# Two scanned recurrences over 64 chunks: a step left free for the Newton update, round 4 behind the first layer, and the check's sums on other engines

**Profile.** The page is one execution under the profiler, slowest core; times in us unless marked ns, Lnnn a source line. Parts: engine busy times, 40 slices in busy tenths (PEclk is TensorE's granted clock), DMA queues, the critical chain, the costliest instruction groups (busy, mean ns, idle before and its releaser), DMA issues.

```text
span 95.9 us, 3697 instructions; the slowest of 8 cores (93.9 to 95.9 us)
## 1 busy us (share of the span) xinstructions
PE 73.6 (77%) x1418; PEld 60.7 (63%) x1418; DVE 65.7 (68%) x293; ACT 60.4 (63%) x252; POOL 15.7 (16%) x41
## 2 busy tenths in 40 slices
PE   4689999999999999769977855979568687667110
PEld 1189899888878877558776754967456476455000
DVE  0010877547778999899738336499999999998300
ACT  6032323678886877748644357378979799799900
POOL 3000014334344333314323100000000000000000
PEclk9999999999999999999999999999999999999955
DMA  1994000000000000000000000000000000013100
GB/s 18 279 220 147 0 0 7 0 7 3 7 0 3 7 0 7 0 0 7 0 7 7 0 0 0 7 0 3 0 7 0 3 0 0 7 55 109 55 14 0
DMA packets 1604, 2.36 MB, mean 25 GB/s; under 512 B 176, under 2 KB 944, under 8 KB 1584
## 3 DMA queue, kind: packets, MB, share of 16 engines
q1 hardware_dynamic: 1584, 2.10, 7.9%
HBM read 1.58 MB, written 0.52 MB: 22 GB/s over the span
## 4 chain that ended last, share of the span: by engine, by line
PE 36%; DVE 32%; ACT 15%; issue 7%; DMA 5%; DVEq 0%; ACTq 0%
PE acc L264 18%; PE gates_bank L264 15%; DVE mixed L678 10%; DMA first_sb<-first_dram 5%; DVE gated L668 4%; DVE slopes L684 3%; DVE mixed L651 3%; ACT h L451 3%; DVE moves L702 2%; DVE mixed L641 2%; DVE h L706 2%; ACT unused_gates L502 2%; ACT unused L496 2%; ACT gates_bank L491 1%; ACT h L446 1%
## 5 line engine op out<-in xcount | busy, mean ns | idle before, releaser
L264 PE MATMUL gates_bank<-h,w1h_sb 128*64 128x128 f32 x512 | 35.3, 277 | 10.8 <-ACT h L451 6.0
L264 PEld LDWEIGHTS gates_bank<-h,w1h_sb 128*64 128x64 f32 x512 | 27.4, 137 | 15.4 <-ACT h L451 10.7
L264 PE MATMUL acc<-h,wh_flat 128*64 128x64 f32 x528 | 22.9, 230 | 2.5 <-DVE acc L630 1.8
L264 PEld LDWEIGHTS acc<-h,wh_flat 128*64 128x64 f32 x528 | 18.9, 140 | 7.0 <-ACT h L436 4.6
L678 DVE SCALAR_TENSOR_TENSOR mixed<-h,leak,gated 128x64 f32<-128x64 f32 x64 | 15.3, 284 | 0.6 <-ACT h L451 0.6
L451 ACT ACTIVATE h<-mixed 128x64 f32<-128x64 f32 x64 | 13.0, 224 | 3.4 <-DVE mixed L678 2.8
L436 ACT ACTIVATE h<-acc 128x128 f32<-128x128 f32 x30 | 8.3, 276 | 8.6 <-PE acc L264 8.1
L630 DVE COPY acc<-xw 128x128 f32<-128x128 f32 x35 | 10.2, 291 | 4.3 <-ACT h L436 3.6
L651 DVE SCALAR_TENSOR_TENSOR mixed<-h,leak,mixed 128x64 f32<-128x64 f32 x52 | 12.3, 282 | 1.0 <-ACT h L446 0.8
L491 ACT ACTIVATE gates_bank<-pre 128x256 f32<-128x256 f32 x28 | 10.7, 385 | 0.5
L641 DVE TENSOR_TENSOR mixed<-gates_bank,z 128x256 f32<-128x256 f32 x16 | 6.8, 427 | 5.5 <-ACT gates_bank L471 5.5
(11 more groups left out here) (71 smaller groups left out, 71.1 us busy)
## 6 DMA issues: line engine op xcount, KB each, us to landing
first_sb<-first_dram SPq DMA_DIRECT2D x1, 388.0 KB, 4.3
out_dram<-out_cols SPq DMA_DIRECT2D x3, 128.0 KB, 1.7
wh_flat<-wh_dram SPq DMA_DIRECT2D x1, 256.0 KB, 4.9
fourth_sb<-fourth_dram SPq DMA_DIRECT2D x1, 256.0 KB, 5.6
w1z_sb<-w1z_dram SPq DMA_DIRECT2D x1, 256.0 KB, 5.9
w1h_sb<-w1h_dram SPq DMA_DIRECT2D x1, 256.0 KB, 6.1
third_sb<-third_dram SPq DMA_DIRECT2D x1, 128.0 KB, 4.8
out_dram<-out_cols SPq DMA_DIRECT2D x2, 64.0 KB, 1.6
```

The costliest lines, as they stand in the source:

```text
L264: done = nc.tensor.matmul(out_rows[TILE * i:TILE * (i + 1)], w[:, c, o * P + TILE * i:o * P + TILE * (i + 1)], rows, start=start, stop=Fal ...
```

**Starting point.**

- time, median of 3: 97.79 us (97.38 to 98.28)
- the profiled execution: 97.82 us; span of its slowest core 95.9 us, cores 93.9 to 95.9
- TensorE, VectorE, ScalarE, GpSimd busy: 73.6, 65.7, 60.4, 15.7 us
- granted TensorE clock, core 1: full in every slice up to the last two
- chain that ended last: TensorE 36%, VectorE 32%, ScalarE 15% of the span

**Reference program.**

```python
def layer0(x, h0, Wx, Wh, b):            # x: 4 x 512 x 256
    # h = tanh(x_t @ Wx + b + h @ Wh), all h returned
def layer1(h_t, z, W, b, alpha):         # Wh, Wz = W[:, :256], W[:, 256:]
    # gate = sigmoid(h @ Wh.T + z_t @ Wz.T + b)
    # h = tanh(h * (1 - alpha) + gate * z_t), all h returned
z = x + layer0(x, cond, ...)
out = z + layer1(cond, z, ...)
```

**Modification.**

1. Round 3 of layer 1 is put one step of layer 0 later (t = 23 to 30). The Newton update of round 2 goes into the step left free, behind the copy that seeds layer 0's step 23, and the gates' product of VectorE for round 3's first pair goes behind the update.
2. Round 4 runs wholly behind layer 0's last step, all eight steps in halves. The order of TensorE's work for round 4 changes: the products with z are issued ahead of those with h (z of the pairs 0 to 2 beside t = 26 to 31), and the copies that keep them and the gates are placed anew between ScalarE's steps.
3. The check: the two one-sided sums of each stretch on ScalarE (four activations and their accumulator reads) become a square and a maximum on VectorE. Layer 0's stretch is taken in round 4 instead of round 8. The first gates' sum moves into round 8, and one activation bounds all six columns before TensorE adds them up.
4. The general path works in loops that always take row 0 and turn the tiles by one row, instead of 8 steps written out, on ScalarE and VectorE. It is not entered with these inputs.

```diff
+
+
+
+def beside(t):
+    since = t - LAG
+    if since >= SLOPED * STEPS:
+        since = since - 1 if since > SLOPED * STEPS else -1
+    return (since // STEPS + 1, since % STEPS) if 0 <= since < 3 * STEPS else (0, 0)
 
 
...
@@ -374,20 +384,15 @@
                     if o == 1:
                         done.then_inc(summed1, 1)
 
-                if t == 26:
-                    final_z(0, [0])
-                if t == 27:
-                    final_z(0, [1])
-                if t == 28:
-                    final_h(0, [0])
-                if t == 29:
-                    final_h(0, [1])
-                    final_z(1, [0])
-                if t == 30:
-                    final_z(1, [1])
-            final_h(1)
+                if 26 <= t:
+                    final_z((t - 26) // PIECE, [(t - 26) % PIECE])
+                if 29 <= t < 31:
+                    final_h(0, [t - 29])
+                if t == 31:
+                    final_h(1, [0])
+            final_h(1, [1])
+            final_z(3)
             for p in range(2, PIECES):
-                final_z(p)
                 final_h(p)
             for n in range(5, ROUNDS + 2):
                 for p in range(PIECES):
...
-                pe.wait_ge(weighed, columns + 1)
-                for column in part:
-                    done = add_excess(column, start=column == 0, stop=column == EXCESS - 1)
+            pe.wait_ge(weighed, 1)
+            for column in range(WEIGHTS):
+                done = add_excess(column, start=column == 0, stop=column == WEIGHTS - 1)
             done.then_inc(counted, 1)
 
@@ -490,18 +494,11 @@
                     act.wait_ge(gate_ready, job(n, p))
                 nc.scalar.activation(bank_piece(p), bias1[:, :, :, :] if n == 3 else piece(pre, p), ACT.Copy).then_inc(seeded1, 1)
 
-            def weigh_stretches(layer):
-                act.wait_ge(apart_made, 1 if layer == 0 else 3)
-                for i, sign in enumerate((1.0, -1.0)):
-                    weighed_i = nc.scalar.activation(unused[:, 2 * layer + i, :, 1:CHUNKS], (apart1 if layer else apart)[:, :, 1:CHUNKS], ACT.Relu,
-                                                     bias=limits[:, 0:1], scale=sign, accum_out=excess[:, 2 * layer + i:2 * layer + i + 1])
-                weighed_i.then_inc(weighed, 1)
-
             def weigh_gates(p):
-                act.wait_ge(apart_made, (2, 4, 5, 6)[p])
-                nc.scalar.activation(unused_gates[:, p, :], apart_gates[:, p, :], ACT.Square, accum_out=square_sums[:, p:p + 1]).then_inc(summed_squares, 1)
-
-            act.wait_ge(cleared, 3)
+                act.wait_ge(gates_apart_made, p + 1)
+                nc.scalar.activation(unused_gates[:, p, :], apart_gates[:, p, :], ACT.Square, accum_out=weights[:, 2 + p:3 + p]).then_inc(gates_weighed, 1)
+
+            act.wait_ge(cleared, 2)
             nc.scalar.activation(warm[:, :], ones[:, :], ACT.Sigmoid)
             act.wait_ge(first_loaded, DMA_INC)
             nc.scalar.activation(first_gate[:, :], bias1_cols, ACT.Sigmoid).then_inc(begun, 1)
@@ -522,45 +519,47 @@
                     seed_bias(3)
                     act.wait_ge(mixed_ready, NC)
                     nc.scalar.activation(start1(1)[:, :, 1:CHUNKS], whole(together)[:, :, 0:CHUNKS - 1], ACT.Tanh).then_inc(begun, 1)
-                since = t - LAG
-                if 0 <= since < 3 * STEPS:
-                    n, k = since // STEPS + 1, since % STEPS
+                n, k = beside(t)
+                if n:
                     step1(n, k)
 
                     if n == SLOPED and k > 0:
                         square(k - 1)
                     if n == SLOPED and k == 0:
                         square_last()
-                since = t - (LAG - 2)
-                if 0 <= since < 3 * STEPS:
-                    n, p = since // STEPS + 1, since % STEPS // PIECE
-                    if since % PIECE == 0:
-                        if n == 1:
-                            keep(p)
-                        gate_in_place(n, p)
-                    else:
-                        seed1(n, p)
-                if t == 28:
+                if t < LAG + SLOPED * STEPS - 2:
+                    since = t - (LAG - 2)
+                    if since >= 0 and since % PIECE == 0:
+                        if since < STEPS:
+                            keep(since // PIECE)
+                        gate_in_place(since // STEPS + 1, since % STEPS // PIECE)
+                    elif since >= 0:
+                        seed1(since // STEPS + 1, since % STEPS // PIECE)
+                elif t in (21, 23, 25, 27):
+                    gate_in_place(3, (t - 21) // PIECE)
+                elif t in (22, 24, 26):
+                    seed1(3, (t - 22) // PIECE)
+                elif t == 28:
                     keep(0, last=True)
-                if t == 29:
-                    gate_in_place(4, 0)
-                if t == 30:
-                    step1(4, 0)
+                elif t == 29:
+                    seed1(3, 3)
+                elif t == 30:
                     keep(1, last=True)
-                if t == 31:
-                    step1(4, 1)
+            gate_in_place(4, 0)
+            keep(2, last=True)
+            late_step1(0)
             gate_in_place(4, 1)
+            late_step1(1)
+            seed1(4, 0)
             late_step1(2)
-            seed1(4, 0)
-            keep(2, last=True)
+            keep(3, last=True)
             late_step1(3)
             gate_in_place(4, 2)
             seed1(4, 1)
             late_step1(4)
-            keep(3, last=True)
+            gate_in_place(4, 3)
             late_step1(5)
             seed1(4, 2)
-            gate_in_place(4, 3)
             late_step1(6)
             open_gate(5, 0)
             seed1(4, 3)
@@ -587,18 +586,18 @@
                         seed1(n, 3)
                     if n < ROUNDS and k in (4, 6):
                         seed1(n + 1, (k - 4) // 2)
-                    if n == ROUNDS and k == 4:
-                        weigh_stretches(0)
                     if k in (3, 5, 7):
                         open_gate(n + 1, (k - 3) // 2, after=n == ROUNDS)
-            weigh_gates(0)
+                    if n == ROUNDS and k == 6:
+                        weigh_gates(0)
+            weigh_gates(1)
             open_gate(ROUNDS + 1, 3, after=True)
-            weigh_stretches(1)
-            for p in range(1, PIECES):
-                weigh_gates(p)
-
-            act.wait_ge(summed_squares, PIECES)
-            nc.scalar.activation(excess[:, 4:EXCESS], square_sums[:, :], ACT.Relu, bias=limits[:, 1:2]).then_inc(weighed, 1)
+            weigh_gates(2)
+            weigh_gates(3)
+
+            act.wait_ge(gates_weighed, PIECES)
+            act.wait_ge(stretches_weighed, 2)
+            nc.scalar.activation(excess[:, :], weights[:, :], ACT.Relu, bias=limits[:, :]).then_inc(weighed, 1)
 
             act.wait_ge(checked, 1)
             with if_again(act):
...
@@ -654,7 +653,10 @@
 
             def mix_late(k):
                 for c in range(NC):
-                    dve.wait_ge(h1_ready, h1_done(4, k - 1, c))
+                    if k == 0:
+                        dve.wait_ge(starts_ready, NC * 3 + c + 1)
+                    else:
+                        dve.wait_ge(h1_ready, h1_done(4, k - 1, c))
                     if c == 0:
                         dve.wait_ge(gated_ready, job(4, k // PIECE))
                     nc.vector.scalar_tensor_tensor(acc0[c][:, 0:CHUNKS], before1(4, k)[:, c, :], leak[:, c:c + 1], ring(4, k // PIECE)[:, k % PIECE, c, :],
@@ -710,7 +712,16 @@
 
             def gates_apart(p):
                 dve.wait_ge(gate_ready, job(ROUNDS + 1, p))
-                nc.vector.tensor_tensor(apart_gates[:, p, :], flat(gate, p), flat(gate_after, p), ALU.subtract).then_inc(apart_made, 1)
+                nc.vector.tensor_tensor(apart_gates[:, p, :], flat(gate, p), flat(gate_after, p), ALU.subtract).then_inc(gates_apart_made, 1)
+
+            def square_stretches(layer):
+                dve.wait_ge(apart_made, layer + 1)
+                one = apart1 if layer else apart
+                nc.vector.tensor_tensor(apart_squares[:, layer, :, 1:CHUNKS], one[:, :, 1:CHUNKS], one[:, :, 1:CHUNKS], ALU.mult).then_inc(stretch_squared, 1)
+
+            def weigh_stretches(layer):
+                dve.wait_ge(stretch_squared, layer + 1)
+                nc.vector.tensor_reduce(weights[:, layer:layer + 1], apart_squares[:, layer, :, 1:CHUNKS], mybir.AxisListType.XY, ALU.max).then_inc(stretches_weighed, 1)
 
             def compare(agree, one, other):
 
@@ -748,42 +759,45 @@
                     for c in range(NC):
                         first_start = nc.vector.tensor_scalar(whole(together)[:, c, :], z[:, STEPS - 1, c, :], first_gate[:, c:c + 1], None, ALU.mult)
                     first_start.then_inc(mixed_ready, NC)
-                since = t - 1 - LAG
-                if since == -1:
+                if t == LAG:
```

(129 more changed lines are left out.)

**Effect.** Run time went down by 8.6%.

The kernel after takes 89.59 us (median of 4 runs, 89.08 to 91.0) beside 98.03 us of the kernel before in the same comparison; the ratio is 0.9141, with a 95% interval of 0.9054 to 0.9229. That is 8.4 us less, twice what was predicted. Executions in which the cores of one die had a lower granted clock than the others are left out of the ratios.

A forecast was written before the change was run, and what follows sets the result against it. Three bounds: round 2's Newton update ahead of layer 0's copy, round 4's order of work, and ScalarE's check sums at the end. 97.8 - 4.0 (round 4) - 0.2 (tail) = 93.6 us, range 92.2 to 95.8 us.

The forecast's parts named there:

- Round 4: Layer 1's round behind layer 0: 7.8 instead of 11.8 us from round 3's scans to its own update, 4.0 us less.
- The smaller general path: The shortened code for the general path, which is not entered: counted as nothing in the time.
- Round 3's update: The Newton update of round 3, which starts one step later: was to end about where it did before.
- The free step: The slot beside layer 0 for round 2's Newton update: was to give layer 0 some 0.3 to 1 us.
- The tail: The check at the kernel's end: 0.76 us leaves ScalarE, VectorE and TensorE get work; 0.2 us less in sum.
- The way in which it was to end slower: ScalarE's seed stalls each step of layer 0 by 0.3 us, round 4 starts 3 us late: about 99 us; chance 0.03.

**Why the prediction was wrong.**

The direction was right, and the size was half of what was measured: 93.6 us (92.2 to 95.8) was predicted, 89.59 us measured, from 98.03 us. The main cause of the outcome is two things of nearly like size: round 4 no longer waits for its gates (3.8 us), and VectorE gets over the general path, which is never entered, 2.6 to 3.3 us sooner, so that the span ends sooner behind its last instruction. A swap of two instructions on VectorE gives another 1.0 us. The prediction had the first and counted the second as nothing.

- **Round 4.** It was predicted to take 7.8 us instead of 11.8 from the scans of round 3's update to its own update, 4.0 less: 1 us until its first step, and 6.8 us from there. It takes 7.98 instead of 11.77 us, 3.8 less, with the first step 1.08 us behind the scans and 6.90 us from there. This step held, in both of its terms and for the reason given: ScalarE's copy of the z sum stood behind layer 1's steps, TensorE's products with h waited for the copy, and the next gates and steps waited for those. With only these copies, and the seed and gates that go with them, put back behind the steps in the new kernel, with the halves and TensorE's new order left, the stretch between the two updates grew from 8.92 to 12.63 us and more (12.70 us in the kernel before). So without the early copies nothing of the gain is left. About 1 us of that loss came by TensorE's clock, which fell to half (a granted clock of 0.51) after two waits of 2 us, so some 2.8 us (an estimate) is what the copies give directly; the early copies in TensorE's old order were not run.
- **The smaller general path, counted as nothing.** This step failed most. The path is not entered, yet all engines jump over it, and the span went on for 4.2 to 4.9 us from the start of VectorE's last instruction. With the general path alone put into loops, that became 1.6 us and the kernel 4.2 us faster by the runs (ratio 0.9575, 0.9478 to 0.9672). With VectorE's loops alone written out again in the new kernel, it was back at 3.8 to 4.1 us. It is VectorE that waits: the other engines have drained 1.0 to 1.2 us after that start, and from VectorE's branch to the instruction behind it, its DRAIN, 3.05 to 3.78 us passed in the kernel before, 0.50 us in the kernel after and 2.75 to 3.00 us with its loops written out. Why the branch takes so long is argued and not shown. Counted in the compiled programs, VectorE has 584 instructions in the kernel before, 482 after and 684 with its loops written out; about 400 of them run. The Trainium skill (Runtime: NRT & Kernel Launch, Instruction fetch mechanics) says that instructions come in blocks of 256, that an engine other than TensorE holds two of them, and that a taken branch to a target outside must wait for a fetch. By that, as an estimate, the jump's target lies in the third block near instruction 580 and near 680, and in the second near 480; the runs agree in which kernels wait, and in that the two that wait have one or two more packets on an instruction queue, 1.7 to 2.0 us after VectorE's last instruction started. What VectorE waits for in the 1.8 us and more between these packets and its DRAIN no row shows, and no run moved the target over the edge of a block with the length kept. The rows of the kernel before had the stretch in plain sight: the span of the profiled core ended 4.1 us after the end of VectorE's last instruction (91.67 plus 0.14 us, in a span of 95.9 us).
- **Round 3's update was to end about where it did.** It came 0.9 us sooner after round 2's start (19.49 us against 20.43 us). That the free step and the later start of round 3 would cancel did not hold: without them, in the new kernel, the update comes at 18.64 us, 0.85 us sooner. Another gain made up for it by chance, the one of the new order of TensorE's work in the middle of layer 0. What brings the 0.9 us is that the change also swapped two calls on VectorE, so that the slope product of round 2 goes ahead of the gates' product. That swap alone, in the kernel before, took the stretch to round 2's update from 10.68 to 9.58 us and that to round 3's from 20.43 to 19.44 us. Before, the slope product ran into GpSimd's addition and took 0.36 to 0.50 us instead of 0.28, and VectorE set the pace of both layers there. The Trainium skill (SBUF — State Buffer, Who interferes with whom) says that a VectorE instruction with two inputs in SBUF contends with a GpSimd instruction that reads SBUF, and that the one issued later is blocked; this case's trace agrees, as the product ends 0.14 to 0.15 us behind the addition wherever it began.
- **The free step, 0.3 to 1 us for layer 0.** It held, at the low end: without it, in the new kernel, layer 0's last tanh and round 4's update both come 0.4 us later. Layer 0's last tanh starts 2.4 us sooner after round 2's start than in the kernel before. The swap gives 1.0 of that and the free step 0.4 us. The 1 us that is left came with the new order of the work, in which TensorE no longer stands for the first kept sum in the middle of layer 0 (0.91 us at 48.69 us before).
- **The tail, 0.2 us.** From round 7's update to VectorE's last instruction it was 0.6 us, and 0.1 us of it is paid in round 4, where the first stretch is now weighed (8.81 us without that work, 8.92 us with it). Right in kind, small in size.
- **The way in which it was to end slower**, ScalarE's seed holding back layer 0's tanh, is real, but once: ScalarE stands for 1.49 us and TensorE for 0.61 us in step 24, not in every step.

**What to carry to other kernels.**

Read the span behind the last busy instruction of every core before a change, and look at which engine drains last and how much code it jumps over: a path that is never entered can cost microseconds at the end, and loops in it can win them back. Where one engine works for two chains in order, a short copy that another engine waits for belongs ahead of the steps that don't need it. And a swap of two instructions in a diff can be worth 1 us while a second engine shares something with them: look at what each would overlap.

**What the runs showed of the hardware that was not expected.**

- A VectorE product of two SBUF tensors (128 x 126, fp32) took 0.28 us by itself and 0.36 to 0.50 us when it began 0.10 to 0.25 us into a GpSimd addition; the additions in the rows above took 0.45 to 0.46 us in both cases.
- TensorE's granted clock fell to the 1.2 GHz level after two idle stretches of 1.96 and 2.05 us with 1.09 us of work between. In the kernel before it stayed at 2.4 GHz through waits of 1.51 and 1.18 us at the same place.
- Behind a taken branch of 0.07 us over instructions that are not run, VectorE's next instruction started after 3.05 to 3.78 us with about 180 of them (the kernel before), after 2.75 to 3.00 us with about 280, and after 0.50 us with about 80.
